# A Winograd convolution's matmuls of 512 columns issued as two of 256

**Profile.** One profiled execution on the slowest core, in us unless ns is written; L12 is line 12 of the kernel. 1 busy time (PEld: TensorE's weight loads), 2 busy tenths in 40 slices (PEclk: granted clock), 3 DMA queues, 4 the chain that ended last, 5 costly groups with the idle time before them and its releaser, 6 DMA issues.

```text
span 1944.4 us, 24185 instructions
## 1 busy us (share of the span) xinstructions
PE 1875.2 (96%) x8788; PEld 837.1 (43%) x8788; DVE 1636.1 (84%) x2327; ACT 712.9 (37%) x843; POOL 484.3 (25%) x504
## 2 busy tenths in 40 slices
PE   6999999999999999999999999999999999999995
PEld 6544444444444444444444444444444444444431
DVE  5659798988979888798888979889798988979777
ACT  2333433433343343433433343343433433343331
POOL 3102213122222223213132222223213122222212
PEclk9999999999999999999999999999999999999997
DMA  4000110111011011010101111010010111000001
GB/s 164 12 22 23 33 44 22 54 34 32 35 44 44 23 45 33 33 44 22 56 33 30 37 43 44 23 44 33 33 45 22 54 33 38 28 22 22 12 33 43
DMA packets 20539, 72.53 MB, mean 37 GB/s; under 512 B 3072, under 2 KB 3264, under 8 KB 20416
## 3 DMA queue, kind: packets, MB, share of 16 engines
q1 hardware_dynamic: 20416, 70.86, 10.8%
HBM read 37.29 MB, written 33.55 MB: 36 GB/s over the span
## 4 chain that ended last, share of the span: by engine, by line
PE 60%; DVE 29%; issue 7%; ACT 2%; POOL 0%; DMA 0%; DVEq 0%; SPq 0%; ACTq 0%; POOLq 0%
PE pair L385 16%; PE pair L387 15%; PE pair L386 15%; DVE rec L814 6%; PE L L433 5%; DVE st L710 3%; DVE sb L828 3%; PE L L467 3%; PE L L465 3%; DVE lv L741 2%; DVE pair L772 2%; DVE pair L771 2%; DVE T L262 2%; DVE sa L827 2%; DVE rec L822 2%
## 5 line engine op out<-in xcount | busy, mean ns | idle before, releaser
L386 PE MATMUL pair<-T,WH 128*128 128x504 f16 (+1 forms) x2304 | 874.7, 380 | 5.7 <-issue 5.7
L385 PE MATMUL pair<-T,WH 128*128 128x504 f16 (+1 forms) x2304 | 875.7, 380 | 3.2 <-DVE T L262 2.3
L387 PE MATMUL pair<-T,WL 128*128 128x504 f16 (+1 forms) x2304 | 874.7, 380 | 0.0
L385 PEld LDWEIGHTS pair<-T,WH 128*128 128x128 f16 x2304 | 227.9, 99 | 319.8 <-issue 70.9
L387 PEld LDWEIGHTS pair<-T,WL 128*128 128x128 f16 x2304 | 225.5, 98 | 278.9 <-issue 7.1
L386 PEld LDWEIGHTS pair<-T,WH 128*128 128x128 f16 x2304 | 225.5, 98 | 265.1 <-issue 19.9
L1057 POOL TENSOR_TENSOR fl<-lv,fh 128x1024 f16<-128x1024 f32 x64 | 140.8, 2200 | 749.2 <-DVE fh L750 749.2
L600 ACT ACTIVATE uall<-pair 128x1024 int16<-128x1024 f32 x192 | 195.4, 1018 | 358.5 <-DVE x L797 179.8
L592 ACT COPY m<-pair 128x512 f32<-128x512 f32 x192 | 112.3, 585 | 537.4 <-PE pair L387 537.2
L814 DVE RECIPROCAL rec<-L 128x512 f32<-128x512 f32 x61 | 204.8, 3358 | 90.2 <-PE L L467 90.2
L1049 POOL TENSOR_TENSOR zl<-zf,zh 128x512 f16<-128x512 f32 x120 | 153.0, 1275 | 406.0 <-ACT zh L614 398.9
(11 more groups left out here) (127 smaller groups left out, 1668.4 us busy)
## 6 DMA issues: line engine op xcount, KB each, us to landing
xs<-in_x_dram SPq DMA_DIRECT2D x64, 512.0 KB, 4.3
out_dram<-x SPq DMA_DIRECT2D x64, 512.0 KB, 2.7
x<-in_L_conv_g_pos_dram SPq DMA_DIRECT2D x3, 576.0 KB, 9.7
x<-in_L_conv_g_neg_dram SPq DMA_DIRECT2D x3, 576.0 KB, 11.3
x<-in_L_conv_Wm_dram SPq DMA_DIRECT2D x2, 32.0 KB, 10.3
x<-in_L_conv_Wq_dram SPq DMA_DIRECT2D x1, 32.0 KB, 11.2
x<-in_L_conv_Wk_dram SPq DMA_DIRECT2D x1, 32.0 KB, 10.9
x<-in_L_conv_Wv_dram SPq DMA_DIRECT2D x1, 32.0 KB, 10.7
```

The source lines that it names most:

```text
L385: nc.tensor.matmul(to, wh, th, start=fresh and y == 1, stop=False, skip_group_check=True)
L386: nc.tensor.matmul(to, wh, tl, start=False, stop=False, skip_group_check=True)
L387: last = nc.tensor.matmul(to, wl, th, start=False, stop=y == 2, skip_group_check=True)
```

**Old kernel.**

- time, median of 3 runs: 1945.37 us (1944.05 to 1945.67)
- profiled execution, its own time: 1946.22 us
- its span: 1944.4 us
- mean granted TensorE clock: 0.993
- TensorE matmuls busy: 1875.2 us (96%), 8788 instructions
- TensorE weight loads busy: 837.1 us (43%), 8788 instructions
- VectorE busy: 1636.1 us (84%)
- ScalarE busy: 712.9 us (37%)
- GpSimd busy: 484.3 us (25%)

**Task.**

```python
# layer 0:  x = x + conv(group_norm(x))
v = dac(x * input_factor)                 # clip to [-1,1], 8 bits, times 0.6
fv = patches(v) + 0.1 * patches(v) ** 3   # 3x3, padding 1
g = g_pos - g_neg                         # [3, 128, 128, 3, 3]
outs = [einsum('bctfyx,ocyx->btfo', fv, g[i]) for i in range(3)]
result = (adc(outs[2]) + sum(adc(outs[i]) * 2 ** (2 - i))) * output_factor + bias
# layer 1:  x = x + attn(group_norm(x))
q, k, v = Wq @ xf, Wk @ xf, Wv @ xf       # 64 channels each
out = Wm @ (q * (exp(B) @ (exp(k) * v)) / (exp(B) @ exp(k)))
```

**Modification.** Each matmul of the convolution covers 4 row pairs (256 columns, or 252 for the shifted taps) in place of 8. A tap group does its nine products for the first four row pairs and then the same nine for the other four, into the two halves of the same PSUM bank. Only the first matmul of the first part has the start flag.

```diff
+PART = TP // 2
...
-            def taps(out, plane, parity, g, j, fresh):
-
-                rows = slice(g * TP, (g + 1) * TP)
-                out = out.rearrange("p (t w) -> p t w", w=W)
+            def taps(out, plane, parity, g, j, fresh, part):
+
+
+                here = slice(part * PART, (part + 1) * PART)
+                rows = slice(g * TP + part * PART, g * TP + (part + 1) * PART)
+                out = out.rearrange("p (t w) -> p t w", w=W)[:, here, :]
 
 
                 for y, lo, hi in ((1, 0, W), (0, 1, W), (2, 0, W - 1)):
                     wh, wl = WH[:, plane, y, j, :], WL[:, plane, y, j, :]
                     th, tl = (t[parity][:, j, rows, y - 1 + lo:y - 1 + hi] for t in (TH, TL))
                     to = out[:, :, lo:hi]
-                    nc.tensor.matmul(to, wh, th, start=fresh and y == 1, stop=False, skip_group_check=True)
+                    nc.tensor.matmul(to, wh, th, start=fresh and y == 1 and part == 0, stop=False, skip_group_check=True)
                     nc.tensor.matmul(to, wh, tl, start=False, stop=False, skip_group_check=True)
                     last = nc.tensor.matmul(to, wl, th, start=False, stop=y == 2, skip_group_check=True)
                 return last
...
-                last = taps(pairs[n % 3][:, j - 1, :], i, parity, g, j, True)
+                for part in range(2):
+                    last = taps(pairs[n % 3][:, j - 1, :], i, parity, g, j, True, part)
                 if j == 2:
                     last.then_inc(mid_ready, 1)
...
-                last = taps(pairs[n % 3][:, j // 3, :], i, parity, g, j, False)
+                for part in range(2):
+                    last = taps(pairs[n % 3][:, j // 3, :], i, parity, g, j, False, part)
                 if j == 3:
                     last.then_inc(conv_ready, 1)
```

**Estimate beforehand.** TensorE was taken to bound the kernel, its convolution matmuls running one behind the other. From 1945 us, 6912 added matmuls at 2.7 ns each, 19 us, with nothing removed, gave 1964 us, range 1950 to 1995 us.

**Outcome.** Slower: a run takes 0.55% more time than it did.

The changed kernel takes 1955.34 us (median of 4, 1954.18 to 1957.6) beside 1945.52 us for the kernel before in the same runs: 9.8 us more, ratio 1.0055 with a 95% interval of 1.004 to 1.0071. The forecast was 1964 us.

A forecast was written before the change was run, and what follows sets the result against it.

The forecast's parts named there:

- TensorE is the bound, and the sum is what one more instruction costs.: Steady part of the convolution: TensorE busy 98.71 of 100 us, matmuls one behind the other; 6912 matmuls and weight loads added.
- The size of it: 2.7 of the 4.8 ns between two starts that are not columns, 19 us.: Convolution matmuls: pace 215.9 ns, columns 211.1 ns; 2.7 ns taken per added instruction, 19 us; all 4.8 ns would give 33 us.
- The rest of the 4.8 ns belongs to the rows of 63, which the taps left and right of the centre read.: Shifted taps of the convolution: part of the 4.8 ns probably belongs to their rows of 63, which stay as many.
- The weight load still fits under a shorter matmul, by 10 ns; one chance in five that it does not.: Load of 98 to 99 ns under a matmul of about 108 ns; 5 ns more would add 35 us, chance 1 in 5.
- The waits of TensorE lie at the ends of the run, so nothing is given back.: TensorE's 23.4 us of waiting for the group sums lie at the run's ends, so the change removes nothing.
- The forecast of the total, 1964 us.: Whole kernel: 1964 us, range 1950 to 1995 us; slower by over 0.2% given 0.86.

**Why the prediction was right on the cost and too high on the total.**

The main cause of the measured 9.8 us: each convolution matmul with its weight load, whatever its width, costs 2.8 ns beside its columns, and the change makes 6912 more of them, on the engine that bounds the kernel. The mean distance between starts was 216.24 ns for 512 columns and is 109.51 ns for 256; 6912 x (2 x 109.51 - 216.24) ns = 19.2 us. Half of it came back, because TensorE waited for other engines at five places of an image and now arrives there later: an image had 1201 ns more of convolution and took 572 ns longer.

- **TensorE is the bound, and the sum is what one more instruction costs.** Right as to the bound: it was busy 98.71 of 100 us in the middle of the run and is busy 99.11. That the chain through the steady part is its matmuls one behind the other was too simple. Over the whole run the chain that ended last lay on TensorE for 60% of the span and on VectorE for 29%; with the change these are 85% and 10%.
- **The size of it: 2.7 of the 4.8 ns between two starts that are not columns, 19 us.** Right; it is 2.78 ns. The prediction took the 2.7 ns without a working, so that it came within 0.1 ns is in part luck. Tap group 3 alone in four parts of 128 columns gave the same term, 56.1 - 53.3 = 2.8 ns. Putting the two halves of each product next to each other, with the same weights, left the pace at 109.5 ns, so it belongs neither to the order nor to a change of weights. Whether it hangs on the matmul or on its weight load stays open, as every matmul in every run had its own load. The Trainium skill, TensorE: Matmul & The Clock Gate, section Back-to-back issue gap, gives a warm gap of N/2.4 + 2.5 ns for an isolated matmul, by which one of 256 columns is estimated at 109.2 ns; the trace agrees within 0.4 ns, at 109.51 ns.
- **The rest of the 4.8 ns belongs to the rows of 63, which the taps left and right of the centre read.** Right. With the first matmul behind those of the second layer left out (its distance is some 4 ns longer on average), a matmul of 8 rows of 63 (504 columns) begins 216.06 ns before the next and one of 512 columns 216.07 ns; with 4 rows 109.42 and 109.43 ns, with 2 rows 56.10 and 56.09 ns. The column that is left out saves nothing, in whatever part it stands, so splitting did not add to it.
- **The weight load still fits under a shorter matmul, by 10 ns; one chance in five that it does not.** It fits, but the margin was read wrongly: it was taken as 108 ns less the 98 ns that the load's record lasts. With matmuls of 128 columns the loads of 98 ns each began every 56 ns and overlapped, and the pace was still columns plus 2.8 ns. The risk that this reading gave was not there at 256 columns. The same section of the Trainium skill has about 81 ns per matmul for a stream of load and matmul at 128 columns; the run with matmuls of 128 columns shows 56.1 ns, and the measurement decides.
- **The waits of TensorE lie at the ends of the run, so nothing is given back.** This is the step that failed. Nearly all of the 23.4 us of the longest wait, that for the group sums, does lie at the ends, but short waits lie in every image: TensorE waits some tenths of a microsecond for the group sums, the mix, the keys and values, and the rounding that frees a PSUM buffer. The list of waits by their total ranked them low. In an image without the loop's jump, the convolution grew by 1201 ns and the time by 572 ns; 230 ns came back at the group sums and 387 ns at the four others. With only the first three of an image's twelve steps halved, 232 of the added 300 ns came back at the group sums behind them and nothing at the other places, and the kernel took 1946.5 us beside 1944.5 us; with the other nine steps halved it took 1953.2 us, and 412 of the added 900 ns were left in an image.
- **The forecast of the total, 1964 us.** Too high by 9 us, nearly all of it from that step, as the cost itself was forecast as 19 us and is 19.2; the measured 1955.3 us lay inside the range of 1950 to 1995 us, near its low end.

**What to carry to other kernels.**

Read the cost of splitting instructions from the distance between starts in a stretch without waits, not from the length of a record: matmul and load records overlap. Then look in the steady loop, not in the list of the longest waits, for small waits of the same engine behind the added work: each takes back at most its own length, and only what was added ahead of it. Here 300 ns added ahead of a wait of 230 ns cost 72 ns: added work is nearly free until the wait is used up, and costs its full time from there on.

**What was not expected of the hardware.**

**A shifted tap's 63 columns cost 64.** Starts lie 216.06 ns apart for 504 columns (8 rows of 63) and 216.07 ns for 512, though 8 columns would be 3.3 ns at 2.4 GHz.

**The jump of the loop grew with matmuls of 128 columns ahead of it.** The images are done two by two in a hardware loop. Those in which it starts over take 1.75 us more than the others before, 1.68 us with the change and 2.75 us where the last tap group of the loop's body was in 128-column parts. The timeline of that kernel at the jump:

```profile
964.00 0.22 PE L391 MATMUL pair<-T,WL 128*128 128x126 f16 x1
...
966.85 0.39 PE L389 MATMUL pair<-T,WH 128*128 128x512 f16 x1 [2.63 <-ACT uall L608]
```

That the sequencer gets less time ahead when its matmuls are short would explain it; no run here shows that, and halving every matmul did not lengthen the jump.

**A pause at the jump can be followed by a stretch at the lower clock.** In the kernel whose two halves of each product directly follow each other, TensorE was idle for 2.17 us at one jump; the stretches around it (us, busy times, granted clock, DMA):

```profile
960.00:964.80 4.80, 2.63 (x25) 2.12 (x23) 4.72 (x10) 3.29 (x4) 0.00 (x0) 1.00 0.02 3
964.80:968.20 3.40, 3.40 (x18) 2.44 (x17) 2.35 (x4) 0.98 (x1) 1.27 (x1) 0.50 0.03 7
968.20:972.00 3.80, 3.80 (x33) 2.99 (x31) 1.41 (x3) 0.66 (x2) 0.97 (x1) 1.00 0.12 44
```

The clock was at 2.4 GHz up to the pause, 1.2 GHz for 3.4 us behind it, and 2.4 GHz again. Matmuls began 213 ns apart in these 3.4 us, 16 of them where 31 would have begun, so about 1.6 us were lost. The same stands twice in the trace with nine of the twelve steps halved, behind pauses of 2.03 and 1.93 us, and that execution (1956.91 us) was the slowest of its four. The length of the pause does not decide it: no such stretch followed the longest jump pause of the change, 2.04 us, nor one of 2.12 us in the kernel shown above, nor any of the five of 2.63 to 2.96 us where one tap group in four was in parts of 128 columns. What does decide it stays open. This may be what widened the times of these kernels (1951.14 to 1956.91 us with nine steps halved), but only one execution of each has a trace, so that stays open too.
